# A four-layer cross-attention kernel: other ring depths, the order of loads and Newton steps, idle products at the start, and another way of transposing the last four slots

### What is the reference?

```python
# wide (x: 16x128x128, ctx: 16x128x256)
q, k, v = x @ Wq, ctx @ Wk, ctx @ Wv            # 16 heads of 64
logits = q @ k.T * 64 ** -0.5 + col_bias         # two pairs of token columns get -20 * (1 - mask)
x = softmax(logits) @ v @ Wo + bo + x
# narrow
xn = x * rsqrt(mean(x * x) + 1e-5) * norm_w
q, k, v = xn @ wq, ctx @ wk, ctx @ wv            # 16 query heads of 8, 4 kv heads
x = x + softmax(q @ k.T * 8 ** -0.5) @ v @ wo
```

### What was edited?

The rings become PR 8, PTR 6, RAWS 5. From slot 24 on, raw loads are issued behind a slot's write and crossing. The three Newton steps of the narrow layer's inverse root run in three slots, each behind the slot's `norm`, and its mean starts earlier. The token rows take two comparisons in place of six (negative indices get 128 added first). Fourteen products of the identity run on TensorE first, the first scores run ahead of the bias product, and the first k product waits for each half of the context separately. The last four slots' probabilities are kept in plain order, transposed by TensorE into a projection bank, and copied by ScalarE or VectorE; the last four units have new slots, and two of them use a score bank.

```diff
-RAWS = 3
+RAWS = 5
...
-PR, PTR, DR = 6, 8, 8
+PR, PTR, DR = 8, 6, 8
 TLAG, OLAG, YLAG = 2, 7, 2
+EARLY, WARM, ENDING = 24, 14, 4
...
+    if kind == "w" and s == WS - 1 and p >= 4:
+        return NS + (0, 1, 1, 2)[p - 4]
...
+    if ws == WS - 1 and p >= 4:
+        return NS + (1, 2, 2, 3)[p - 4]
...
+    for n in range(NS - ENDING, NS):
+        put(min(n + 2, NS), "t", n)
     for ng in range(NG):
         f = AT["n", ng, 0, 0]
-        put(f - (12 if ng else 9), "mean", ng)
+        put(f - (16 if ng else 9), "mean", ng)
...
-NSQ = {AT["n", ng, 0, 0] - (14 if ng else 10): ng for ng in range(NG)}
-NDIAG = {AT["n", ng, 0, 0] - (11 if ng else 8): ng for ng in range(NG)}
+NSQ = {AT["n", ng, 0, 0] - (18 if ng else 10): ng for ng in range(NG)}
+
+NEWTON = 3
+NSTEP = {}
+for _ng in range(NG):
+    for _i in range(NEWTON):
+        NSTEP.setdefault(AT["n", _ng, 0, 0] - (14 - _i if _ng else 8), []).append((_ng, _i))
...
-    return j > 2
+    return j > 1
...
+        def plain(n):
+
+            return probs[:, n % PR, :, :, :].rearrange("p j x k -> p (j x k)").rearrange("p (x t) -> p x t", x=4)
+
+        def spare(kind, s, p):
+
+            return kind == "w" and s == WS - 1 and p in (PAIRS - 3, PAIRS - 1)
+
         def o_bank(*unit):
+            if spare(*unit):
+                return ps_s[NS % SRING]
             return ps_o[O_NTH[unit] % ORING]
...
-            j = 6
+            def loads(n):
+                for j in range(6, len(RAW)):
+                    if max(RAW[j - RAWS][0] + 2, FIRST) == n:
+                        load(j)
+
+
             for n in range(FIRST, NS + 4):
-                while j < len(RAW) and RAW[j - RAWS][0] + 2 <= n:
-                    load(j)
-                    j += 1
-                if 0 <= n - TLAG - 1 < NS:
+                if n < EARLY:
+                    loads(n)
+                if 0 <= n - TLAG - 1 < NS - ENDING:
                     write(n - TLAG - 1)
-                if (n - TLAG - 1) % 2 == 0 and 0 < n - TLAG - 1 <= NS:
+                if (n - TLAG - 1) % 2 == 0 and 0 < n - TLAG - 1 <= NS - ENDING:
                     cross((n - TLAG - 1) // 2 - 1)
+                if n >= EARLY:
+                    loads(n)
...
+                if n >= NS - ENDING:
+                    pool.tensor_tensor(plain(n), plain(n), rden[:, n % 4, :].unsqueeze(2).to_broadcast([P, 4, T]),
+                                       ALU.mult).then_inc(norm_done, 1)
+                    return
...
-            def diagonals(ng):
-
-                pool.wait_ge(guess_ready, ng + 1)
-                for i in range(3):
-                    step(pool.tensor_tensor(half[:, :], msq[:, :], inv[:, :], ALU.mult))
-                    step(pool.tensor_tensor(half[:, :], half[:, :], inv[:, :], ALU.mult))
-                    step(pool.tensor_scalar(half[:, :], half[:, :], -0.5, 1.5, ALU.mult, ALU.add))
-                    step(pool.tensor_tensor(inv[:, :], inv[:, :], half[:, :], ALU.mult))
-                pool.tensor_tensor(diag, ident[:, :].unsqueeze(1).to_broadcast([P, NB, T]),
-                                   inv[:, :].unsqueeze(2).to_broadcast([P, NB, T]), ALU.mult).then_inc(diag_ready, 1)
+            def newton(ng, i):
+
+                if i == 0:
+                    pool.wait_ge(guess_ready, ng + 1)
+                step(pool.tensor_tensor(half[:, :], msq[:, :], inv[:, :], ALU.mult))
+                step(pool.tensor_tensor(half[:, :], half[:, :], inv[:, :], ALU.mult))
+                step(pool.tensor_scalar(half[:, :], half[:, :], -0.5, 1.5, ALU.mult, ALU.add))
+                step(pool.tensor_tensor(inv[:, :], inv[:, :], half[:, :], ALU.mult))
+                if i == NEWTON - 1:
+                    pool.tensor_tensor(diag, ident[:, :].unsqueeze(1).to_broadcast([P, NB, T]),
+                                       inv[:, :].unsqueeze(2).to_broadcast([P, NB, T]), ALU.mult)\
+                        .then_inc(diag_ready, 1)
...
+                for what in NSTEP.get(n, ()):
+                    newton(*what)
...
-                if p == 0 and ws < G:
-                    for k in range(KT):
+                for k in range(KT):
+                    if p == 0 and ws < G:
                         wait_lower(pe, RAW_AT["c", g, k])
-                for k in range(KT):
...
+            def t_piece(n):
+                wait_bank(pe, "t", n)
+                pe.wait_ge(norm_done, n + 1)
+                for x in range(4):
+                    mm = pe.transpose(bank_of("t", n)[:, x * T:(x + 1) * T], plain(n)[:, x, :], ident[:, :])
+                mm.then_inc(made, 1)
+
             def weigh(kind, s, p):
                 first = AT[kind, s, p, 0]
-                wait_crossed(pe, first // 2)
-                wait(pe, o_lo, O_NTH[kind, s, p] + 1 - ORING)
+                if first < NS - ENDING:
+                    wait_crossed(pe, first // 2)
+                else:
+                    wait_used(pe, "t", first)
+                    wait_used(pe, "t", first + 1)
+                if spare(kind, s, p):
+                    pe.wait_ge(exp_done, NS - SRING + 1)
+                if kind == "w" and s == WS - 1 and p > PAIRS - 3:
+                    wait(pe, o_lo, O_NTH[kind, s, p - 2] + 1)
+                elif not spare(kind, s, p):
+                    wait(pe, o_lo, O_NTH[kind, s, p] + 1 - ORING)
...
+            for _ in range(WARM):
+                pe.matmul(ps_s[0][:, 0:P], ident[:, :], ident[:, :], start=True, stop=True)
             for n in range(FIRST, LAST):
                 if n == 0:
+                    wide_scores(0)
...
+            def t_copy(n):
+                wait_made(act, "t", n)
+                act.wait_ge(o_ready, O_NTH[SLOTS[n - PTR][:3]] + 1)
+                sign_used(act.activation(probsT[:, n % PTR, :, :, :].rearrange("p i x q -> p x i q"),
+                                         bank_of("t", n)[:, :].rearrange("p (x i q) -> p x i q", x=4, i=NB32), ACT.Copy),
+                          "t", n)
...
+                    if n < NS - ENDING:
+                        dst, src = probs[:, n % PR, :, j, :], sc.rearrange("p (b k) -> p b k", b=NB32)
+                    else:
+                        dst, src = plain(n)[:, j, :], sc
+                    last = act.activation(dst, src, ACT.Exp, scale=scale, bias=nmax[:, n % 4, j:j + 1],
...
-                row_step(dve.tensor_scalar(tok_f[:, :, 2:4], tok_f[:, :, 0:2], float(T), None, ALU.add))
+
+                row_step(dve.tensor_scalar(tok_f[:, :, 2:4], tok_f[:, :, 0:2], 0.0, float(T), ALU.is_lt, ALU.mult))
                 row_after(4)
                 row_step(dve.tensor_copy(alpha[:, :], mask))
 
             def make_rows():
+                row_after(5)
+                row_step(dve.tensor_tensor(tok_f[:, :, 0:2], tok_f[:, :, 0:2], tok_f[:, :, 2:4], ALU.add))
                 row_after(6)
+                row_step(dve.tensor_tensor(mask, mask, alpha[:, :].bitcast(F32), ALU.subtract))
+                row_after(7)
                 row_step(dve.tensor_scalar(own, iota_f, tok_f[:, 0, 0:1], None, ALU.is_equal))
                 row_step(dve.tensor_scalar(of_b, iota_f, tok_f[:, 1, 0:1], None, ALU.is_equal))
-                row_step(dve.tensor_tensor(mask, mask, alpha[:, :].bitcast(F32), ALU.subtract))
-                for j in range(1, 4):
-                    row_after(3 * j + 4)
-                    find_token(0, j, own)
-                    row_after(3 * j + 5)
-                    find_token(1, j, of_b)
-                    row_after(3 * j + 6)
-                    if j == 1:
-                        row_step(dve.tensor_scalar(mask, mask, marks[:, 2:3], None, ALU.mult))
-                    elif j == 2:
-                        row_step(dve.scalar_tensor_tensor(out=alpha[:, :], in0=alpha[:, :].bitcast(F32),
-                                                          scalar=marks[:, 1:2], in1=mask, op0=ALU.mult, op1=ALU.add))
-                row_after(17)
+                row_after(8)
+                row_step(dve.tensor_scalar(mask, mask, marks[:, 2:3], None, ALU.mult))
+                row_after(9)
+                find_token(0, 1, own)
+                row_after(10)
+                find_token(1, 1, of_b)
+                row_after(11)
+                row_step(dve.scalar_tensor_tensor(out=alpha[:, :], in0=alpha[:, :].bitcast(F32),
+                                                  scalar=marks[:, 1:2], in1=mask, op0=ALU.mult, op1=ALU.add))
+                row_after(13)
                 row_step(dve.scalar_tensor_tensor(out=of_b, in0=of_b, scalar=marks[:, 0:1], in1=own, op0=ALU.mult,
                                                   op1=ALU.mult))
-                row_after(18)
+                row_after(15)
...
-                if 0 <= n - TLAG < NS:
+                if 0 <= n - TLAG < NS - ENDING:
                     turn(n - TLAG)
+                for piece in PIECES.get(n - 1, ()):
+                    if piece[0] == "t" and piece[1] % 2 == 0:
+                        t_copy(piece[1])
```

(27 more changed lines are left out.)

### Where does the old version spend its time?

The page is one execution under the profiler, slowest core; times in us unless marked ns, Lnnn a source line. Parts: engine busy times, 40 slices in busy tenths (PEclk is TensorE's granted clock), DMA queues, the critical chain, the costliest instruction groups (busy, mean ns, idle before and its releaser), DMA issues.

```text
span 782.3 us, 19181 instructions
## 1 busy us (share of the span) xinstructions
PE 724.6 (93%) x5761; PEld 570.7 (73%) x5761; DVE 561.1 (72%) x2569; ACT 620.1 (79%) x2570; POOL 352.6 (45%) x427
## 2 busy tenths in 40 slices
PE   5989999999999999999998887989998989899996
PEld 3767777777777778877686675767776767688774
DVE  6466676766766767778978686888878887576673
ACT  4787887878887877778989697898988788777781
POOL 4653543434663333435456555564544544233330
PEclk9999999999999999999999998999999999999997
DMA  6385665556776555446666667666666666655555
GB/s 188 108 248 175 204 191 167 186 166 189 214 222 193 175 166 166 152 158 203 215 217 198 215 202 233 199 216 216 204 201 205 213 202 211 211 159 167 162 176 175
DMA packets 185670, 149.96 MB, mean 192 GB/s; under 512 B 13824, under 2 KB 148064, under 8 KB 185568
## 3 DMA queue, kind: packets, MB, share of 16 engines
q1 hardware_dynamic: 184912, 148.69, 61.0%
q10 hardware_dynamic: 656, 0.06, 0.1%
HBM read 80.53 MB, written 68.16 MB: 190 GB/s over the span
## 4 chain that ended last, share of the span: by engine, by line
PE 49%; DMA 19%; DVE 10%; SPq 10%; issue 6%; ACT 6%; POOL 1%; ACTq 0%; DVEq 0%
DMA blocks<-probs 17%; SPq L390 9%; PE ps_p L477 9%; PE ps_p L479 8%; PE ps_p L478 8%; PE ps_s L587 8%; PE ps_o L612 7%; ACT probs L763 4%; PE ps_y L477 3%; DVE probs L935 2%; PE ps_y L479 2%; PE ps_y L478 2%; DVE o_hl L940 2%; DMA raw<-in_raws 2%; DVE ps_s L918 1%
## 5 line engine op out<-in xcount | busy, mean ns | idle before, releaser
L763 ACT ACTIVATE probs<-ps_s,nmax 128x128 f32<-128x128 f32 x1024 | 366.2, 388 | 115.4 <-DVE nmax L918 84.6
L435 POOL TENSOR_TENSOR probs<-probs,rden 128x512 f32<-128x512 f32 x256 | 266.3, 1041 | 388.9 <-DVE rden L929 388.4
L918 DVE CUSTOM_DVE_ANT_0 ps_s<-ps_s,bias 128x128 f32<-128x128 f32 x768 | 200.1, 325 | 110.2 <-issue 110.2
L763 ACT ACTIVATION_READ_ACCUMULATOR probs<-ps_s,nmax 128x1 f32 x1024 | 232.5, 227 | 0.0
L935 DVE STREAM_TRANSPOSE probs<-probs 128x512 f32<-128x512 f32 x256 | 177.3, 692 | 2.9 <-POOL probs L435 2.9
L612 PE MATMUL ps_o<-probsT,v_sb 128*64 128x128 f32 x1536 | 106.9, 282 | 20.1 <-issue 13.8
L587 PEld LDWEIGHTS ps_s<-k_sb,q_sb 64*128 64x128 f32 x1536 | 94.8, 190 | 42.0 <-ACT probs L763 31.3
L587 PE MATMUL ps_s<-k_sb,q_sb 64*128 64x128 f32 x1536 | 113.4, 288 | 7.7 <-ACT probs L763 7.6
L612 PEld LDWEIGHTS ps_o<-probsT,v_sb 128*64 128x64 f32 x1536 | 83.9, 138 | 39.7 <-issue 27.7
L918 DVE DVE_READ_ACCUMULATOR2_ANT nmax<- 128x1 f32 x768 | 110.7, 144 | 0.0
L477 PE MATMUL ps_p<-c_hl,w_hl 128*128 128x512 f32 x192 | 79.6, 415 | 15.1 <-DVE c_hl L849 7.3
(11 more groups left out here) (111 smaller groups left out, 1140.8 us busy)
## 6 DMA issues: line engine op xcount, KB each, us to landing
blocks<-probs SPq DMA_DIRECT2D x256, 256.0 KB, 2.8
probsT<-blocks SPq DMA_DIRECT2D x512, 128.0 KB, 2.7
raw<-in_raws SPq DMA_DIRECT2D x29, 256.0 KB, 3.6
raw<-in_raws SPq DMA_DIRECT2D x24, 192.0 KB, 3.0
xT<-in_x SPq DMA_DIRECT2D x4, 256.0 KB, 4.4
out_x<-xT SPq DMA_DIRECT2D x4, 256.0 KB, 3.3
v_sb<-in_rows ACTq DMA_DIRECT2D x1, 49.5 KB, 3.2
tok_i<-in_tokens ACTq DMA_DIRECT2D x1, 1.5 KB, 2.7
```

Of the source, the lines that this page charges most:

```text
L435: pool.tensor_tensor(p, p, rden[:, n % 4, :].unsqueeze(1).unsqueeze(3).to_broadcast([P, NB32, 4, BL]), ALU.mult).then_inc(norm_done, 1)
L763: last = act.activation(probs[:, n % PR, :, j, :], ps_s[n % SRING][:, j * T:(j + 1) * T].rearrange("p (b k) -> p b k", b=NB32), ACT.Exp, s ...
L918: last = dve.tensor_tensor_reduce(sc, sc, bias[:, layer, :], 1.0, FAR, ALU.add, ALU.min, nmax[:, n % 4, j:j + 1])
```

### How long did it take before?

| | |
|---|---|
| median of 3 runs | 783.88 us |
| profiled execution | 784.4 us, span 782.3 us |
| TensorE matmul busy | 724.6 us (93%), mean granted clock 0.984 |
| ScalarE busy | 620.1 us (79%) |
| VectorE busy | 561.1 us (72%) |
| POOL busy | 352.6 us (45%) |
| DMA | 149.96 MB, 61% of 16 engines' span |

### Did it help?

New time over old: 0.9729, so faster.

The changed kernel takes 762.9 us (median of 4 runs, 761.95 to 764.09), the kernel before 783.49 us beside it: a ratio of 0.9729, 95% interval 0.9694 to 0.9765. The forecast was 757 us, range 745 to 770.

A forecast was written before the change was run, and what follows sets the result against it. TensorE was taken as the bound in the middle, busy outside the narrow layer, its idle time at start, narrow layer and end. Gains 3 + 3 + 15 + 6.5 = 27.5 us from 783.9 gave about 757 us, range 745 to 770.

The forecast's parts named there:

- The end: From the last write to the last crossing's landing: four transposes and a copy replace 11.3 us of DMA and issue; gain 6.5 us.
- the line: At the end: three weigh-and-project units that ran inside the transfer wait now stand in line, costing about 3 us.
- The narrow layer: TensorE is idle 34.9 us of 400 there; the changes should remove about half, 15 us.
- Eight buffers, loads behind the exchange, and a POOL that isn't held by a whole Newton chain should remove about half: In the narrow layer: these three changes together remove about half of TensorE's 34.9 us idle time, 15 us.
- ScalarE's 20.4 us of waits for writes: In the narrow layer: ScalarE waits this long for writes that free probability buffers, given as a reason for the 15 us.
- The raw load of 3.74 us on the chain: In the narrow layer: a single raw load, behind which the queue of writes stands, given as a reason for the 15 us.
- The start: TensorE idles 9.3 us of the first 20 and 4.3 between 30 and 50; 3 us gained from each.
- 3 us for fewer comparisons: In the first 20 us: four of six comparisons go, first scores precede the bias product, idle products come earlier; 3 us.
- 3 for raw loads between 30 and 50 us: TensorE is idle 4.3 us there, with raw loads sharing the queue; the deeper raw ring should give 3.
- The shorter ring of transposed slots: Narrow layer, eight to six: crossings wait for products, 0.75 us for some 64 pairs, 48 us lost; slower over 1%: 0.03.

### Why was the prediction right in its sum, and where it was not?

The measured gain is 2.7%, 20.6 us, and two causes of it are shown, the end and the raw loads. The forecast gain was 27.5 us; of the 6.7 that are missing in the pair of traces, one of either kernel (20.8 us), the start has 5 and the end 1.2. First, the last four slots no longer pass through DRAM. From the last slot's sums to the end the kernel before took 18.44 us, and the changed one 13.10; in the eight traces in which TensorE did the last transposes it was 13.0 to 13.2 us, and 18.4 to 19.7 in the three in which it did not. That is 5.3 us. Second, the raw loads, with five buffers in place of three: in the narrow layer ScalarE, which takes its work in the order of its program, no longer stands for a weight load (1.31 and 3.54 us between slots 144 and 156 in the kernel before, none there in the changed one). Slots 144 to 156 of the 256 (a slot counted from the reciprocal of its sums on VectorE) took 30.24 to 34.04 us in six kernels with five buffers and 36.05 to 38.34 in five with three, 5.5 us by the middle ones (31.75 and 37.25); by slot 168 some 3.6 of these are left. The raw loads alone (five buffers, and issue behind a slot's write and crossing), put on the kernel before, brought 0.9926 (0.9893 to 0.9959), 5.8 us. The rest, some 10 us, is only in part accounted for.

- **The end, forecast 6.5 us, measured 5.3.** The forecast was that 11.3 us of transfers go, that transposes and a copy take 2, and that three units which had run inside that wait now stand in line for 3. The mechanism was right. The mis-sized term was the line: from the last sums at 748.40 to the last addition's start at 757.85 the changed kernel takes 9.45 us, with four `weigh` of about 1 us and their halves and projections one behind the other. One unit behind a landing took 3.5 us in the kernel before; so transposes, copy and line together took 5.9 us in place of 5, and of these the last slot's four transposes and a copy only 1.6.
- **The narrow layer, forecast 15 us, 14.5 in the pair of traces; that the amount fits is luck, for the reasons were mostly wrong.** The step that failed was "Eight buffers, loads behind the exchange, and a POOL that isn't held by a whole Newton chain should remove about half". It took ScalarE's 20.4 us of waits for writes as time to be had. With the old rings put back into the changed kernel (six buffers of probabilities, eight of transposed ones) they returned (24.2 us), the narrow layer took 359.3 us against 355.7, and the ratio of the whole, 0.9783 (0.9731 to 0.9835), isn't clear of that of the change. What the eight buffers do take away is one stall: between slots 132 and 138, where ScalarE stood 3.66 us for a write in the kernel before, the six kernels with eight took 13.7 to 14.2 us and the five with six 14.7 to 20.3. The queue waited 122.4 us for writes to land before the change and 122.0 after it, and 111.5 to 125.8 over all traces, whatever the ring: deeper buffers don't shorten the round trip. Newton's steps, which take 3.9 us of POOL ahead of a norm, were worth nothing alone (0.9989, 0.9960 to 1.0019). The raw load of 3.74 us on the chain, which the prediction took for one that holds the writes, kept ScalarE waiting 0.18 us. The loads that did cost time came later, between slots 144 and 156, and the deeper raw ring, which the prediction counted only at the start, is part of what took them away. Of the changes to this layer only the raw loads are shown to matter alone. Their order is not separated from the buffers by the times: with either put back the ratio was 0.983 to 0.985, in both cases clear of the 0.9729 of the change, and with both 0.981, so putting back a second part cost nothing more.
- **The start, forecast 6 us, 0.95 measured.** The prediction took off 3 us for fewer comparisons, and 3 for raw loads between 30 and 50 us. The second came: TensorE was busy 19.39 us of those 20 in place of 15.73. The first turned into a loss: slot 0's sums came 1.52 us later. With more raw buffers POOL makes lower halves without a pause from 8.78 us on, and three of VectorE's operations on the token rows, 0.27 to 0.28 us each while POOL is still, took 1.03 to 1.30 beside it. With three raw buffers put back, so that POOL pauses for loads, the rows were ready at 13.8 to 14.0 us, 0.6 to 0.8 earlier than in the kernel before: so much of the 3 us for fewer comparisons is seen. With POOL held back until the rows were made, they were ready at 11.2 us in place of 16.5 (1.0 of these 5.3 us is an earlier landing of x), and slot 24 came 5.8 us earlier than in the changed kernel. The idle products didn't keep the clock up either: TensorE ran the first k and q products at the full clock, stood 4.2 us for the rows and then ran at the low one, and the mean granted clock of the first 20 us was 0.86, against 0.91 before; with POOL held back it was 1.00.
- **The shorter ring of transposed slots**, the way to a slower time, cost nothing: the queue has no wait for a product in the trace, and with eight slots back the kernel was no faster.

Left open: what makes some 4 to 8 us of the 20.6. End 5.3, raw loads 5.8, Newton 0.9 and the start 1 to 4.3 (by so much slot 24 came earlier in the seven kernels with the changed start; it came 0.7 us earlier in one without it) add up to 13 to 16.3. The kernel with raw loads and rings both put back was still 13.9 us faster than the kernel before, and its narrow layer took 358.6 us in its trace, where the kernel before with Newton's steps alone took 370.9, although the narrow layer of these two is issued in the same order. Of these 12.3 us 4.5 lie between slots 132 and 138, where the length of the stall for a write goes with how late the queue is: the pair of writes ahead of slot 138 was issued 6.6 and 6.9 us after slot 132's sums in the two kernels with the long stall (the kernel before, and that one with Newton's steps alone) and landed 4.8 and 5.0 us later; in the three others with six buffers its first write was issued 4.1 to 5.2 us after these sums, and in the kernel with raw loads and rings put back it landed after 3.2. Why the queue is later in some traces isn't shown. The two traces are of different chips. No run repeats both on one chip, so whether that is the chip or the state in which the rings enter the layer is not known.

The Trainium skill, page "SBUF — State Buffer", section "SBUF: two separate sides", says that VectorE and GpSimd share one pair of ports as an exclusive lock, for VectorE operations in a two-port mode or with two inputs in SBUF, and that the loser blocks for the whole instruction rather than sharing bandwidth. The trace agrees in the main: three of VectorE's four operations of 96x128 at the head of the rows took 0.75 to 1.03 us longer while POOL ran, beside subtractions on POOL of 1.0 to 1.3 us each; the fourth, a subtraction of two tensors, took 0.28 us in both traces.

### What carries over to other kernels?

A wait of 20 us in a loop through DRAM isn't 20 us to win: ask what the waiter feeds, and whether the queue's own wait (here 122 us before and after) will only hand the time to the next engine. Nor does the length of a wait say which ring to deepen: ScalarE waited 20.4 us for writes and 5.0 for raw loads, and the raw loads changed alone brought 5.8 us, while the probability ring put back cost 3.6 us of the narrow layer in one trace, which the times of the whole don't tell from nothing. And before letting GpSimd start earlier, look at what VectorE does on the critical path at that time: here some 4 us of a chain of small operations were lost that way.

### What did the runs show of the hardware?

Three VectorE operations on 96x128 floats in SBUF with one tensor input took 0.27 to 0.28 us each with POOL still and 1.03 to 1.30 us while POOL ran its subtractions back to back. A shorter one of 96x4 floats took 0.98 us beside POOL and 0.15 without it. In the changed kernel TensorE was at 2.4 GHz at 7.8 us, behind idle products since 1.5 us (granted clock 1.00 from 5 to 8 us; products on 128x512 started 0.23 us apart), and at 1.2 GHz at 17 us, when it had stood 4.2 us (granted clock 0.50 from 16 to 18 us; 0.43 us apart).
